# Residual sum and outer norm moved to GpSimd, one norm step more of lag, and a new order of late norm steps, weight loads and quantisations between attention output and FFN

### Which function is being tuned?

```python
x = x + _layernorm(attn(_layernorm(x)))   # attn: gated quadratic + linear attention, @ Wo.T, then _ln(out, ln2_w, ln2_b)
x = x + _layernorm(ffn(_layernorm(x)))
...
def ffn(z):                               # d = 1024, f = 4096, LoRA rank 16
    h = z @ fake_quant(W_fc).T + b_fc + 2 * (z @ A_fc.T) @ B_fc.T
    h = gelu(h)
    return h @ fake_quant(W_proj).T + b_proj + 2 * (h @ A_proj.T) @ B_proj.T
...
def fake_quant(w):
    scale = max(abs(w)) / 127
    return clip(round(w / scale), -128, 127) * scale
```

### Which lines change?

The sum x + outer norm moves from VectorE (`tensor_add` in `ln_step`) to GpSimd, which then stores it. The statistics of the sum are taken one step later, and Z2 another step later, so there are 20 norm steps in place of 19; XB has four buffers, OL two. VectorE takes norm step 0 ahead of the first quantisations, which are spread over the next steps, and quantises four W_fc tiles or more between the last three norm steps. ScalarE takes norm steps 17 to 19 after the gelus 1, 5 and 9. SyncE issues 13 transposes ahead of the ninth weight load and the last three behind W_fc tiles 7, 11 and 15; the first four W_fc tiles are loaded again only after Wo's last part has landed. BFCT (the second LoRA factor) is loaded later.

```diff
-LN_STEPS = NT + 3
+LN_STEPS = NT + 4
...
-    XB = at("XB", 3 * 1024, BF16, RW)
+    XB = [at("XB%d" % i, 1024, BF16, RW + o * KB)
+          for i, o in enumerate((0, 2, 4, 58))]
...
-    OL = at("OL", 1024, BF16, RW + 10 * KB)
+    OL = [at("OL%d" % i, 1024, BF16, RW + o * KB)
+          for i, o in enumerate((10, 16))]
...
             spread_max(0)
+            sp.wait_ge(wo3_s, 16)
             for o1 in range(4):
                 sp.wait_ge(mx_s, 61 + o1)
                 sp.dma_start(out=stg_at(o1), in_=wfc_h[o1]
...
             for n in range(4, len(order)):
                 if n == 8:
-                    for u in range(NT):
...
-                        sp.wait_ge(y2t_s, 16 * (u + 1))
+                    for u in range(13):
+                        transpose_z2(u)
+                if order[n - 1] in (("f", 7), ("f", 11), ("f", 15)):
+                    transpose_z2(13 + order[n - 1][1] // 4 - 1)
...
+            for u in range(NT):
+                xb = XB[u % 4][:, :]
+                g.wait_ge(olnev_s, u + 1)
+                g.wait_ge(xb_s[u % 4], 16 * (u // 4 + 1))
+                g.tensor_tensor(out=xb, in0=xb, in1=OL[u % 2][:, :], op=OP.add
+                                ).then_inc(x2_s, 1)
+                g.wait_ge(x2_s, u + 1)
+                g.dma_start(out=x2_scr[u * 128:(u + 1) * 128, :], in_=xb
+                            ).then_inc(st_s[u % 4], 16)
+                t = u + 2
+                if 4 <= t < NT:
+                    g.wait_ge(z2ev_s, t - 3)
+                    g.wait_ge(st_s[t % 4], 16 * (t // 4))
+                    x_again(t)
...
-                if i >= 3:
-                    u = i - 3
+                if i >= 4:
+                    u = i - 4
...
             lora1_out(0)
             ln_step(16)
-            ln_step(17)
-            h_out(0, 0)
-            ln_step(18)
-            for o1 in range(1, 8):
+            for o1 in range(NF):
                 h_out(0, o1)
-            for o1 in range(8, NF):
-                h_out(0, o1)
+                if o1 in (1, 5, 9):
+                    ln_step(17 + o1 // 4)
...
-                if 2 <= i <= NT + 1:
-                    u = i - 2
-                    xb = XB[:, (u % 3) * 1024:(u % 3 + 1) * 1024]
-                    v.wait_ge(olnev_s, u + 1)
-                    v.wait_ge(xb_s[u % 3], 16 * (u // 3 + 1))
-                    v.tensor_add(out=xb, in0=xb, in1=OL[:, :]
-                                 ).then_inc(x2_s, 1)
+                if 3 <= i <= NT + 2:
+                    u = i - 3
+                    xb = XB[u % 4]
                     v.wait_ge(x2_s, u + 1)
                     stats(xb[:, 0:512], xb[:, 512:1024], 2, nx3[:, 2, :])
...
-            scales(0, QS)
-            v.wait_ge(vmm_s, 64)
-            for o1 in range(3):
-                quant_fc(o1)
             v.wait_ge(ln2_s, 32)
             ln_step(0)
             gated(3, 2, 0)
-            quant_fc(3)
+            scales(0, QS)
+            v.wait_ge(vmm_s, 64)
+            quant_fc(0)
+            quant_fc(1)
             ln_step(1)
             gated(3, 2, 2)
+            quant_fc(2)
             ln_step(2)
             gated(3, 3, 0)
+            quant_fc(3)
             ln_step(3)
...
-            for i in range(8, LN_STEPS):
+            for i in range(8, NT + 1):
                 ln_step(i)
             n_pj = 0
             for o1 in range(4, NF):
                 quant_fc(o1)
+                if o1 in (5, 9, 13):
+                    ln_step(17 + o1 // 4 - 1)
                 if proj_after(o1):
                     quant_pj(n_pj)
```

More of the change, by code:

```diff
@@ L69, in y_count @@
     return c // 2 + 1 if k == 0 else 8 * k - 4 + c + 1
-LN_STEPS = NT + 3
+LN_STEPS = NT + 4
 def ln_slots(i):
-    return (0 if i < NT else 1 if i < NT + 2 else 2), min(max(i, 1), 3)
+    return (0 if i < NT else 1 if i < NT + 2 else 2), (
+        3 if i >= 4 else 2 if i >= 2 else 1)
 class Count:
@@ L271, in build_nc @@
     lor_s = sm("ld_lora1")
+    bf_s = sm("ld_lora1_b")
     late_s = sm("ld_lora2")
@@ L279, in build_nc @@
     qsc_s = [sm("max_moved0"), sm("max_moved1")]
-    xb_s = [sm("x_again%d" % i) for i in range(3)]
-    st_s = [sm("x2_stored%d" % i) for i in range(3)]
+    xb_s = [sm("x_again%d" % i) for i in range(4)]
+    st_s = [sm("x2_stored%d" % i) for i in range(4)]
     y2t_s = sm("z2_transposed")
@@ L384, in _, with transpose_z2 @@
             order += [("f", NF + o1) for o1 in range(NF)]
+            def transpose_z2(u):
+                sp.wait_ge(z2ev_s, u + 1)
+                if u:
+                    sp.wait_ge(y2t_s, 16 * u)
+                o = (u // 8) * 8192
+                y3 = Y[:, o:o + 8192].rearrange("p (c k) -> p c k", c=8)
+                sp.dma_start_transpose(
+                    out=y3[:, :, (u % 8) * 128:(u % 8 + 1) * 128],
+                    in_=Z2[:, (u % 2) * 1024:(u % 2 + 1) * 1024]
+                ).then_inc(y2t_s, 16)
             for n in range(4, len(order)):
                 if n == 8:
-                    for u in range(NT):
[L388 to L395, removed]
-                        sp.wait_ge(y2t_s, 16 * (u + 1))
+                    for u in range(13):
+                        transpose_z2(u)
+                if order[n - 1] in (("f", 7), ("f", 11), ("f", 15)):
+                    transpose_z2(13 + order[n - 1][1] // 4 - 1)
                 kind, i = order[n - 4]
@@ L411, in rstd, with x_again @@
                                 ).then_inc(rs_s, 1)
+            def x_again(t):
+                g.dma_start(out=XB[t % 4][:, :],
+                            in_=x_h[t * 128:(t + 1) * 128, :]
+                            ).then_inc(xb_s[t % 4], 16)
             g.iota(PIDX[:, :], [[1, 1]], channel_multiplier=1,
@@ L464, in _ @@
             g.dma_start(out=WOL[:, :], in_=wo_h[3]).then_inc(wo3_s, 16)
-            g.wait_ge(vmm_s, 64)
-            g.dma_start(out=BFCT[:, :], in_=bfct_h).then_inc(lor_s, 16)
             g.wait_ge(pamm_s, 56)
[L469 to L482, removed]
+            for t in range(4):
+                if t == 3:
+                    g.wait_ge(pamm_s, 64)
+                x_again(t)
+            g.dma_start(out=BFCT[:, :], in_=bfct_h).then_inc(bf_s, 16)
+            for u in range(NT):
[11 more added lines that the diff above has]
+                    g.wait_ge(st_s[t % 4], 16 * (t // 4))
+                    x_again(t)
             g.wait_ge(womm_s, NT)
@@ L485, in _ @@
             g.dma_start(out=BPJF[:, :], in_=bpj_h).then_inc(late_s, 16)
-            for i in range(3):
-                g.wait_ge(st_s[i], 16 * len(range(i, NT, 3)))
+            for i in range(4):
+                g.wait_ge(st_s[i], 16 * (NT // 4))
             g.wait_ge(fmm_s, NF)
@@ L785, in ffn1 @@
                     pe.wait_ge(t1ev_s, h + 1)
+                    pe.wait_ge(bf_s, 16)
                 col = (o1 // 2) * 128
@@ L830, in _ @@
                 wo_tile(t)
-            pe.wait_ge(lor_s, 32)
+            pe.wait_ge(lor_s, 16)
             pe.wait_ge(y2t_s, 16 * 8)
@@ L1003, in ln_step @@
                     u = i - 2
-                    a.activation(out=OL[:, :], in_=ZT[u % 3][:, :],
+                    if u >= 2:
+                        a.wait_ge(x2_s, u - 1)
+                    a.activation(out=OL[u % 2][:, :], in_=ZT[u % 3][:, :],
                                  func=ident, bias=LB[:, o + 1:o + 2],
@@ L1013, in ln_step @@
                                  ).then_inc(zev_s, 1)
-                if i >= 3:
-                    u = i - 3
+                if i >= 4:
+                    u = i - 4
                     if u >= 2:
                         a.wait_ge(y2t_s, 16 * (u - 1))
-                    elif u == 0:
-                        a.wait_ge(pamm_s, 64)
                     a.activation(out=Z2[:, (u % 2) * 1024:(u % 2 + 1) * 1024],
-                                 in_=XB[:, (u % 3) * 1024:(u % 3 + 1) * 1024],
+                                 in_=XB[u % 4][:, :],
                                  func=ident, bias=LB[:, o + 2:o + 3],
@@ L1294, in quant_pj @@
                     v.wait_ge(olnev_s, NT)
+                if i == 9:
+                    v.wait_ge(z2ev_s, NT)
+                    v.wait_ge(st_s[3], 16 * (NT // 4))
                 if i == 12:
@@ L1298, in quant_pj @@
                     for b in range(3):
-                        v.wait_ge(st_s[b], 16 * len(range(b, NT, 3)))
+                        v.wait_ge(st_s[b], 16 * (NT // 4))
                 quantise(QS2, wpj_at(PORD[i]), q2_s)
```

### Where does the old version spend its time?

The page is one execution under the profiler, slowest core; times in us unless marked ns, Lnnn a source line. Parts: engine busy times, 40 slices in busy tenths (PEclk is TensorE's granted clock), DMA queues, the critical chain, the costliest instruction groups (busy, mean ns, idle before and its releaser), DMA issues.

```text
span 1000.7 us, 13435 instructions; the slowest of 8 cores (995.1 to 1000.7 us)
## 1 busy us (share of the span) xinstructions
PE 933.4 (93%) x4864; PEld 424.0 (42%) x4864; DVE 507.7 (51%) x878; ACT 322.7 (32%) x433; POOL 64.6 (6%) x105
## 2 busy tenths in 40 slices
PE   1688999999999999999969999999999999999993
PEld 1344444444444444444423444444444444444441
DVE  6677564533615447888866767604224334021221
ACT  2666642232232213555572232102103332311110
POOL 6001000000000010111110000001000000000000
PEclk9899999999999999999979999999999999999996
DMA  7745288495873298455558877903114442001111
GB/s 156 199 93 138 67 200 228 149 225 106 250 178 125 86 144 95 104 98 105 113 119 293 271 246 256 299 2 120 39 64 158 134 157 88 1 32 64 60 36 43
DMA packets 53266, 133.63 MB, mean 134 GB/s; under 512 B 21584, under 2 KB 22224, under 8 KB 51664
## 3 DMA queue, kind: packets, MB, share of 16 engines
q1 hardware_dynamic: 42816, 96.61, 31.7%
q0 software_dynamic: 10096, 36.01, 19.0%
q10 hardware_dynamic: 288, 0.14, 0.1%
HBM read 134.66 MB, written 12.58 MB: 147 GB/s over the span
## 4 chain that ended last, share of the span: by engine, by line
PE 72%; DVE 13%; DMA 8%; issue 3%; ACT 2%; SPq 0%; DVEq 0%; POOL 0%; ACTq 0%; POOLq 0%
PE PP L814 22%; PE PP L775 20%; PE PP L568 10%; PE PP L551 9%; DVE ST L1091 3%; DMA STG<-wfc 3%; DVE ST L1093 3%; PE PP L585 2%; DMA Y<-Z 2%; PE PP L604 2%; DMA scr_q<-MXC 2%; PE PP L611 1%; PE PP L791 1%; DVE ZT L1337 1%; DVE ZT L1334 1%
## 5 line engine op out<-in xcount | busy, mean ns | idle before, releaser
L775 PE MATMUL PP<-Y,WB 128*128 128x512 bf16 x1024 | 231.1, 384 | 8.3 <-ACT H L1029 6.5
L814 PE MATMUL PP<-WPJ,H 128*128 128x512 bf16 x896 | 197.8, 379 | 0.0
L775 PEld LDWEIGHTS PP<-Y,WB 128*128 128x128 bf16 x1024 | 98.6, 99 | 132.7 <-issue 21.9
L814 PEld LDWEIGHTS PP<-WPJ,H 128*128 128x128 bf16 x896 | 87.4, 98 | 106.3 <-issue 1.3
L1278 DVE TENSOR_SCALAR STG<-STG,QS 128x1024 f32<-128x1024 f32 x96 | 72.1, 751 | 99.2 <-PE PP L775 69.1
L1029 ACT ACTIVATE H<-PP,COLS,QS 128x1024 bf16<-128x1024 f32 x64 | 73.7, 1199 | 147.9 <-PE PP L791 147.9
L1091 DVE BATCH_NORM_STATS2 ST<-PP 128x6 f32<-128x512 f32 x32 | 22.1, 690 | 147.6 <-PE PP L822 147.4
L1249 DVE TENSOR_TENSOR U<-PP,U 128x512 bf16<-128x512 f32 x64 | 42.9, 691 | 102.9 <-ACT U L919 70.0
L1232 DVE TENSOR_REDUCE MXP<-STG 128x1 f32<-128x1024 f32 x64 | 75.7, 1212 | 18.1 <-DMA STG<-wfc 11.9
L911 ACT ACTIVATE V<-PP 128x512 bf16<-128x512 f32 x64 | 38.0, 595 | 96.0 <-PE PP L551 95.7
L919 ACT ACTIVATE U<-PP,COLS 128x512 bf16<-128x512 f32 x64 | 43.9, 686 | 62.6 <-PE PP L568 62.6
(11 more groups left out here) (148 smaller groups left out, 971.6 us busy)
## 6 DMA issues: line engine op xcount, KB each, us to landing
STG<-wfc SPq DMA_DIRECT2D x96, 512.0 KB, 4.9
STG<-wpj SPq DMA_DIRECT2D x64, 512.0 KB, 5.4
STG<-x SPq DMA_DIRECT2D x16, 512.0 KB, 10.3
out<-OUT POOLq DMA_DIRECT2D x16, 512.0 KB, 3.0
XB<-x POOLq DMA_DIRECT2D x16, 256.0 KB, 5.5
scr_x<-XB POOLq DMA_DIRECT2D x16, 256.0 KB, 5.5
X2T<-scr_x POOLq DMA_DIRECT2D x16, 256.0 KB, 3.9
WA<-wv POOLq DMA_DIRECT2D x2, 1024.0 KB, 14.1
```

What stands on the lines that cost most here:

```text
L775: m = pe.matmul(ps[:, nh * 512:(nh + 1) * 512], WF[:, (o1 % 4) * 1024 + c * 128: (o1 % 4) * 1024 + (c + 1) * 128], y_at(h, c, nh * 512, 51 ...
L814: pe.matmul(ps[:, nh * 512:(nh + 1) * 512], H[:, f * 1024 + i * 128: f * 1024 + (i + 1) * 128], wpj_at(f)[:, nh * 512:(nh + 1) * 512], sta ...
```

### What were the times without the change?

| | |
|---|---|
| time, median of 3 runs | 1003.86 us (1003.79 to 1005.17) |
| profiled execution: time; span of the slowest core | 1002.36 us; 1000.7 us |
| TensorE busy, matmul | 933.4 us (93%) |
| VectorE, ScalarE, GpSimd busy | 507.7, 322.7, 64.6 us |
| TensorE's waits from 370 to 410 us | 1.34 (for Wo's last part), 1.37 and 0.77 us (both for VectorE's gating) |
| granted TensorE clock from 410 to 490 us, and from 490 to 532 us | 1.00; 0.88 |

### What was predicted before the run?

TensorE was taken to bound the output stage, with its waits and half-speed matmuls, 18.8 us, on the path; some would stay, leaving about 14 us: 1003.9 - 14 = 990 us, 8 times in 10 between 985 and 998.

### What happened to the run time?

The kernel now needs 0.62% less time.

The changed kernel takes 999.46 us (median of 5 runs) where the kernel before took 1004.01 us in the same series; the ratio of the two kernels on record is 0.9938, with a 95% interval from 0.9910 to 0.9966, in which the quotient of the two medians, 0.9955, lies too. It is faster, by 4.5 us in place of the 14 us that were forecast. One of its five runs took 1170.09 us with four cores at a lower granted clock; ratios here leave such runs out. The span of the profiled slowest core fell by 2.8 us, from 1000.7 to 997.9 us, with TensorE's mean granted clock 0.979 after and 0.980 before.

A forecast was written before the change was run, and what follows sets the result against it.

The forecast's parts named there:

- a ceiling of 18.8 us: Output stage and joint: 10.9 us of waits at the joint, 4.4 us of half-speed matmuls, 3.5 us of early waits.
- a rest of about 5 us: Part of the 18.8 us expected to stay: third gelu 1 to 2 us, early waits and late weight tiles some 3.
- what would leave the path: At the joint, TensorE's waits: 2.53 us for T1, 6.49 for the first gelu, 1.85 for a weight tile.
- The estimate of 2.3 us for GpSimd's sum: Output stage: 2048 f32 columns took GpSimd 4.51 us, so half as many take about 2.3 us, well inside a step.
- 1 to 2 us for the third gelu and some 3 us of the early waits and of late weight tiles: At the joint and before it: losses expected to stay, the gelu's from norm step 17 on ScalarE between gelus.
- 4.4 us at half speed: Joint, after the first wait: two weight tiles take 5.31 and 6.31 us where 3.61 us is full speed.
- the clock should hold: At the joint: VectorE's step, 0.69 us shorter, falls below TensorE's pace, T1 comes in time, and the clock stays up.
- the early waits of 3.5 us: TensorE's waits from 370 to 410 us, counted as lying on the path and in the ceiling of 18.8 us.
- The strongest rival named in the prediction: Joint: late norm steps and transposes hold TensorE 6.5 us each, clock falls; 33 us lost, about 1018 us; slower: chance 0.07.

### Why was the prediction right in direction and wrong in size?

The forecast was 990 us, between 985 and 998, from a ceiling of 18.8 us of waits and half-speed matmuls and a rest of about 5 us that would stay. The kernel took 999.46 us: the direction held, and the gain was 4.5 us. Counted like the ceiling, 16.0 us stayed on the slowest core, 12.6 at the joint and 3.4 ahead of it, not 5. The difference to 18.8 is the 2.8 us by which that core's span fell.

Right: what would leave the path. The waits of 2.53 us for T1, of 6.49 us for the first gelu and of 1.85 us for a late weight tile are gone in the changed kernel. The norm step lost the 0.69 us add and keeps TensorE's pace of 7.33 us a tile. With all sums put back on VectorE the step took 7.59 us again and the T1 wait of 2.4 us came back. The estimate of 2.3 us for GpSimd's sum was right too: it took 2.12 us.

Wrong, and the main cause of the small gain: the term "1 to 2 us for the third gelu and some 3 us of the early waits and of late weight tiles". It priced one late norm step, on ScalarE, and none by what stands ahead of it on VectorE. In the changed kernel ScalarE's step 18 stood 8.34 us for VectorE's half of it, which stood behind a weight tile whose load landed late. TensorE then waited 5.77 us for gelu 6 and ran its next tile in 6.22 us in place of 3.63; for gelu 2 (the third), behind norm step 17, it was 2.60 us and 5.30 us. That is 5.77 + 2.59 + 2.60 + 1.67 = 12.6 us on the slowest core, against 15.3 us at the joint before (the three waits and 4.4 us at half speed). The difference, 2.6 us, is what the joint shows: from the first LoRA product to the second it took 136.5 us before (627.09 - 490.55) and 134.0 after (624.59 - 490.60).

That this order is the cause is shown: with only VectorE's halves of steps 17, 18 and 19 moved ahead of the weight tiles that they stood behind, and ScalarE's and SyncE's order left alone, the kernel took 987.52 us, 11.9 less, and this stretch fell from 132.9 to 122.3 us (medians of eight cores). With step 18 alone moved it took 995.06 us, and a wait of up to 2.9 us for gelu 10 came in the place of the 5.8 us; with steps 17 and 18 moved, 993.52. The late load itself was not the limit: with the steps moved, TensorE waited at most 1.8 us in sum for weight tiles on any core. Why the load was late (loads ahead of it stood in the queue behind a transpose that waits for norm step 17) is read from the trace and was not tested.

Wrong: "the clock should hold". It fell behind three waits, and the tiles behind them took 1.69, 1.67 and 2.59 us more than at full clock, 6.0 us in sum.

Wrong: the early waits of 3.5 us, of which some were to be won, were taken from one core, the slowest; on the other seven the same stretch had 0.8 to 2.6 us (core 7: 0.2 and 0.8). The wait for Wo's last part, up to 1.9 us before, is gone on all cores. Yet the output stage (from the first Wo tile to the LoRA product) did not get shorter. By medians of the cores it took 126.0 against 124.5 us, because GpSimd's first sum held up one VectorE add from 0.69 to 2.43 us just ahead of a gating that TensorE waits for. That wait grew from 0.8 to 1.7 us on all cores; on five the clock fell behind it (126.0 us), on three it held (124.3 us). With this one sum of sixteen put back on VectorE the stage took 123.45 us on all cores and the kernel 996.41. The prediction asked whether GpSimd's sum fits into a step, and not what VectorE does meanwhile.

The strongest rival named in the prediction (late norm steps between gelus, and transposes ahead of weight loads, hold TensorE, and the clock falls with it) came nearest to what happened, without VectorE's place in it. It was sized at 33 us, by three waits of 6.5 us and 4.4 us of half speed behind each, though those 4.4 us had been the sum behind two waits; measured were two waits, 12.6 us with the clock.

The two parts of the change, by themselves: with the sums on GpSimd and the old order at the joint the kernel took 1001.04 us, with the new order and the sums on VectorE 1001.53; the kernel before took 1004.61 us beside them.

### What carries over to other kernels?

When work of two engines is interleaved with a stream of loads, price each late step by the last thing that its slower half stands behind on the other engine's queue, here a weight still being loaded, and not by its own length; a half that needs no load belongs ahead of the loads. When a sum moves to GpSimd, look up which VectorE instruction runs beside it, and whether TensorE waits for that one. And take a wait that is to be won from all cores, not from the slowest alone.

### What did the runs show of the hardware?

GpSimd's add holds up some of VectorE's instructions until about its own end, and others not at all. Held: the bf16 add of two SBUF tiles (2.43 us beside a sum, 0.69 alone), and a quantising TENSOR_SCALAR at 511.50 us (2.66 us beside the sum that ran from 511.50 to 513.61, 0.69 alone). Not held: statistics, 0.67 us beside the sum at 404.17. GpSimd's own sums stayed between 2.11 and 2.16 us. The Trainium skill says of this, on its page "SBUF — State Buffer" (section "SBUF: two separate sides"), that the port pair which the two engines share is an exclusive lock: between a GpSimd instruction and a VectorE instruction with two SBUF inputs or in a 2-port mode, whoever starts first keeps it for the whole instruction. The trace agrees for the add: GpSimd started at 400.83, VectorE's record at 401.12, and VectorE ended 0.56 us behind GpSimd's end, where the add alone takes 0.69.

The granted clock does not follow from the length of a wait alone. It fell behind waits of 1.68, 2.60 and 5.77 us on the slowest core of the changed kernel (0.71, 0.68 and 0.57 in the stretches behind them, a mix of 2.4 and 1.2 GHz). Behind the same wait of 1.68 us it held on cores 0, 3 and 5 (1.00 from 407.2 to 413.2 us) and fell on core 1 (0.72). It also held behind waits of 1.85 us in the kernel before and 1.35 us with the three steps moved (3.61 us for 16 matmuls behind both).

Each norm step between gelus costs ScalarE two table loads of 1.28 us. The Trainium skill gives about 2.66 us for every switch, 1283 ns of load and some 1380 ns of drain ("ScalarE: Activation LUTs", "What ACT_TABLE_LOAD costs"). The rows here show the load's length, but no drain beside it: one load starts at 534.73 us, and the next gelu at 536.03.
